# Differential attention with ternary weight preparation: block product for the group scales, W_o summed in PSUM

### Which function is being tuned?

```python
def _L0_attn_ref(x, Wq, Wk, Wv, Wo, lambda_init):      # H, HD, HHD = 16, 128, 64
    q, k, v = (the 16 heads of x @ Wq, x @ Wk, x @ Wv)
    q1, q2, k1, k2 = (halves of q and k along HD)
    attn1 = softmax(causal(q1 @ k1.T * SCALE)); attn2 = softmax(causal(q2 @ k2.T * SCALE))
    out = (attn1 - sigmoid(lambda_init) * attn2) @ v    # heads side by side: b, t, H*HD
    return out @ Wo

def ternary_quant(w_fp32, g=64):
    w = w_fp32.astype(jnp.bfloat16)
    w_g = w.reshape(-1, g)
    scale = jnp.clip(jnp.mean(jnp.abs(w_g), axis=-1, keepdims=True), 1e-08, None)
    q = jnp.clip(jnp.round(w_g / scale), -1, 1)
    w_hat = (q * scale).reshape(w.shape)
    return w + jax.lax.stop_gradient(w_hat - w)
# of w_gate_up (4096 x 512) and w_proj (512 x 2048)

x = x + _L0_attn_ref(_layernorm(x), Wq, Wk, Wv, Wo, lambda_init)
x = x + _L0_ffn_ref(_layernorm(x), w_gate_up, w_proj)   # uses ternary_quant of both
```

### What was edited?

W_gate_up and W_proj are transposed and cut into 24 tiles of 128 x 1024 on the host, so the groups of 64 lie along the partitions. A block product with a constant 128 x 128 matrix (0.5/64 inside a group's block, 0 outside) gives each element its group's mean, in PSUM banks 0 and 1, and ScalarE copies it out. VectorE clips it, quantises and writes straight into the FFN's tiles; the transposes and their copies are gone. Each of the eight rounds does three tiles. The products with W_o add up in banks 4 to 7 over all rounds and are added into x_res once at the end. ScalarE copies the keys out in place of VectorE. The attention and the scores share banks 2 and 3. The first weights are loaded before the layer begins, and each round's one round earlier. GpSimd goes on making the low halves; it also writes the constant matrix. Lines taken out stand in the kernel above and are mostly left out here.

```diff
@@ -1290,128 +1280,136 @@
+    def load(self, sp, i, k):
+        c, d = self.c, self.c.dram
+        if k < 3:
+            src = d[("L0_attn_Wq", "L0_attn_Wk", "L0_attn_Wv")[k]].rearrange("(c p) n -> p c n", p=P)[:, :, i * 2 * HD:(i + 1) * 2 * HD]
+            c.fill(sp, k, self.f[k] + 1 + i, [(c.raw[k].rearrange("p (c n) -> p c n", c=C), src)])
+        else:
+            src = d["L0_attn_Wo"].rearrange("(h p) n -> p h n", p=P)[:, i * 2:i * 2 + 2, :]
+            c.fill(sp, k, self.f[k] + 1 + i, [(c.raw[k].rearrange("p (h n) -> p h n", h=2), src)])
+    def sync_first(self, sp):
+        for k in range(4):
+            self.load(sp, 0, k)
     def sync(self, sp):
-        c, d = self.c, self.c.dram
-        sp.dma_start(self.mask[:, :], d["causal"]).then_inc(self.in_, 16)
+        d, tw = self.c.dram, self.tw
+        sp.dma_start(self.mask[:, :, :], d["causal"].unsqueeze(1).broadcast_to([P, M, S])).then_inc(self.in_, 16)
         sp.dma_start(self.lam[:, 0, :], d["L0_attn_lambda_init"].unsqueeze(0).broadcast_to([P, H])).then_inc(self.in_, 16)
-        ws = [d[n].rearrange("(c p) n -> p c n", p=P) for n in ("L0_attn_Wq", "L0_attn_Wk", "L0_attn_Wv")]
-        wo = d["L0_attn_Wo"].rearrange("(h p) n -> p h n", p=P)
...
-            round_(n, n)
+        for s in range(2):
+            tw.load(sp, s)
+        for k in range(3):
+            self.load(sp, 1, k)
+        for i in range(PAIRS):
+            tw.load(sp, 3 * i + 2)
+            if i < PAIRS - 1:
+                tw.load(sp, 3 * i + 3)
+            if i < PAIRS - 2:
+                self.load(sp, i + 2, 0)
+            if i < PAIRS - 1:
+                tw.load(sp, 3 * i + 4)
+            if i < PAIRS - 2:
+                self.load(sp, i + 2, 1)
+                self.load(sp, i + 2, 2)
+            if i < PAIRS - 1:
+                self.load(sp, i + 1, 3)
...
     def gpsimd(self, pool):
         nc = self.c.nc
         for h in range(2):
             nc.gpsimd.memset(self.a[h][:, :, :], 0.0).then_inc(self.zero, 1)
+        self.tw.gpsimd(pool)
         for k in range(4):
             self.c.split_low(pool, k, self.f[k] + 1)
...
+        for i in range(PAIRS):
+            if i < PAIRS - 1:
                 for k in range(3):
                     self.c.split_low(pool, k, self.f[k] + 2 + i)
...
+            if i:
                 self.c.split_low(pool, 3, self.f[3] + 1 + i)
...
     def scalar(self, act):
...
+        def out_high(i):
             for h in range(2):
...
+                act.wait_ge(self.o_done, 2 * i + h + 1)
+                nc.scalar.copy(self.oh[h][:, :], c.bank[:, 2 + h, :]).then_inc(self.o_hi, 1)
+        def queries(i, h):
+            act.wait_ge(self.proj, 8 * i + h + 1)
+            if i:
+                act.wait_ge(self.s_done, i)
+            nc.scalar.copy(self.q[:, h, :], c.bank[:, h, :]).then_inc(self.q_out, 1)
+        def keys(i, h):
+            act.wait_ge(self.proj, 8 * i + h + 3)
+            if i:
+                act.wait_ge(self.s_done, i)
+            nc.scalar.copy(self.k[:, h, :], c.bank[:, h, :]).then_inc(self.k_out, 1)
+        def values(i, m):
+            act.wait_ge(self.proj, 8 * i + 5 + m)
+            if i:
+                act.wait_ge(self.o_done, 2 * i)
+            nc.scalar.copy(self.v[:, m, :], c.bank[:, m % 2, 0:2 * HD]).then_inc(self.v_out, 1)
+        def exponentials(i, h):
+            act.wait_ge(self.s_sub, 2 * i + h + 1)
+            nc.scalar.activation(self.s[h][:, :, :], self.s[h][:, :, :], ACT.Exp).then_inc(self.e_done, 1)
+        def probabilities(i, h):
+            act.wait_ge(self.at_done, 2 * i + h + 1)
+            nc.scalar.copy(self.at[h][:, :, :], c.bank[:, 2 + h, :].rearrange("p (m q) -> p m q", m=M)).then_inc(self.at_out, 1)
+        for i in range(PAIRS):
+            last = i == PAIRS - 1
+            if i:
+                out_high(i - 1)
+            tw.scalar_cast(act, 3 * i)
+            tw.scalar_abs(act, 3 * i)
+            queries(i, 0)
+            tw.scalar_cast(act, 3 * i + 1)
+            queries(i, 1)
             if not last:
...
+                c.split_high(act, 0, self.f[0] + 2 + i)
+            tw.scalar_abs(act, 3 * i + 1)
+            keys(i, 0)
+            tw.scalar_cast(act, 3 * i + 2)
+            tw.scalar_abs(act, 3 * i + 2)
+            keys(i, 1)
+            if not last:
+                act.wait_ge(self.proj, 8 * i + 4)
+                c.split_high(act, 1, self.f[1] + 2 + i)
+            values(i, 0)
+            values(i, 1)
+            exponentials(i, 0)
+            values(i, 2)
+            exponentials(i, 1)
+            values(i, 3)
+            tw.scalar_wide(act, 3 * i)
+            tw.scalar_sign(act, 3 * i)
             if not last:
                 c.split_high(act, 2, self.f[2] + 2 + i)
...
+            tw.scalar_sign(act, 3 * i + 1)
+            if i:
                 act.wait_ge(self.y_done, M * i)
                 c.split_high(act, 3, self.f[3] + 1 + i)
+            tw.scalar_wide(act, 3 * i + 1)
             for h in range(2):
...
+                probabilities(i, h)
+            tw.scalar_wide(act, 3 * i + 2)
+            tw.scalar_sign(act, 3 * i + 2)
+        out_high(PAIRS - 1)
...
@@ -1422,118 +1420,97 @@
         ch.wait()
         dve.wait_ge(self.zero, 2)
...
+        def out_low(i):
             for h in range(2):
...
+                dve.wait_ge(self.o_hi, 2 * i + h + 1)
+                v.tensor_tensor(self.ol[h][:, :], c.bank[:, 2 + h, :], self.oh[h][:, :].bitcast(F32), ALU.subtract).then_inc(self.o_lo, 1)
+        def softmax(i):
+            dve.wait_ge(self.s_done, i + 1)
+            mask = self.mask[:, :, :].rearrange("p m k -> p (m k)").unsqueeze(1).broadcast_to([P, 2, M * S])
             for h in range(2):
...
+                ch(v.scalar_tensor_tensor(self.s[h][:, :, :].rearrange("p (a m) k -> p a (m k)", a=2), c.bank[:, 2:4, h * M * S:(h + 1) * M * S], A_SCALE,
+                                          mask, ALU.mult, ALU.add))
+            for h in range(2):
+                s, mx = self.s[h], self.mx[h]
+                if h == 0:
+                    ch.wait()
                 ch(v.tensor_reduce(mx[:, :], s[:, :, :], AX.X, ALU.max))
                 ch.wait()
                 v.tensor_tensor(s[:, :, :], s[:, :, :], mx[:, :].unsqueeze(2).broadcast_to([P, 8, S]), ALU.subtract).then_inc(self.s_sub, 1)
             for h in range(2):
...
+                e, r = self.s[h], self.r[h]
                 dve.wait_ge(self.e_done, 2 * i + h + 1)
                 ch(v.tensor_reduce(r[:, 0, :], e[:, :, :], AX.X, ALU.add))
                 ch.wait()
                 ch(v.reciprocal(r[:, 1, :], r[:, 0, :]))
                 ch.wait()
...
+                ch(v.tensor_scalar(r[:, 1, M:2 * M], r[:, 1, M:2 * M], self.lam[:, 2, i * 2 + h:i * 2 + h + 1], None, ALU.mult))
                 ch.wait()
                 ch(v.tensor_tensor(e[:, :, :], e[:, :, :], r[:, 1, :].unsqueeze(2).broadcast_to([P, 8, S]), ALU.mult))
                 ch.wait()
...
+                if i:
                     dve.wait_ge(self.at_done, 2 * i)
                 for p in range(2):
                     rows = slice(p * S, (p + 1) * S)
                     v.tensor_tensor(self.a[h][rows, :, p * S:(p + 1) * S], e[rows, 0:M, :], e[rows, M:2 * M, :], ALU.add).then_inc(self.a_done, 1)
...
+        for i in range(PAIRS):
+            last = i == PAIRS - 1
+            if i:
+                out_low(i - 1)
+                tw.vector_quantise(dve, ch, 3 * i - 2)
+            if i:
+                tw.vector_quantise(dve, ch, 3 * i - 1)
+            softmax(i)
+            tw.vector_quantise(dve, ch, 3 * i)
+        out_low(PAIRS - 1)
+        for s in (3 * PAIRS - 2, 3 * PAIRS - 1):
+            tw.vector_quantise(dve, ch, s)
+        dve.wait_ge(tw.q_ok, tw.STEPS)
+        for m in range(M):
+            dve.wait_ge(self.y_done, M * (PAIRS - 1) + m + 1)
+            v.tensor_tensor(c.x[:, m, :], c.x[:, m, :], c.bank[:, 4 + m, :], ALU.add).then_inc(self.y_add, 1)
     def tensor(self, pe):
...
+        c, nc, tw = self.c, self.c.nc, self.tw
         w = lambda k: (c.wh[k][:, :].rearrange("p (c n) -> p c n", c=C), c.wl[k][:, :].rearrange("p (c n) -> p c n", c=C))
...
+        def project(i):
             pe.wait_ge(self.o_lo, 2 * i + 2)
             pe.wait_ge(c.split_lo[3], self.f[3] + 1 + i)
...
             for m in range(M):
...
                 for h in range(2):
                     o = tuple(t[h][:, m * P:(m + 1) * P] for t in (self.oh, self.ol))
...
+                    ins = mm3(nc, c.bank[:, 4 + m, :], o, tuple(t[:, h * D:(h + 1) * D] for t in (c.wh[3], c.wl[3])),
+                              i == 0 and h == 0, i == PAIRS - 1 and h == 1)
                 ins.then_inc(self.y_done, 1)
...
+        pe.wait_ge(c.ln_lo, M * self.ln.t + M)
+        for i in range(PAIRS):
             for k in range(2):
                 pe.wait_ge(c.split_lo[k], self.f[k] + 1 + i)
                 for h in range(2):
                     if k == 1:
```

(153 more changed lines are left out.)

185 lines of the change are left out of this document (2 added, 183 removed).

### What does the profiler show before the change?

How to read it: one execution, slowest core, us unless ns; L and a number is a source line. 1 busy time by engine, 2 the same in 40 slices (tenths; PEclk the granted TensorE clock), 3 DMA queues, 4 the chain that set the end, 5 groups by cost and what they waited for, 6 DMA issues and landing times.

```text
span 1167.3 us, 14529 instructions
## 1 busy us (share of the span) xinstructions
PE 940.3 (81%) x5393; PEld 729.8 (63%) x5397; DVE 716.8 (61%) x1078; ACT 491.5 (42%) x755; POOL 270.3 (23%) x250
## 2 busy tenths in 40 slices
PE   6887989998967678777778969987348875899996
PEld 5775546786846566666666854354228764788884
DVE  7444665676643797897797547889784535333333
ACT  2455662335533566576574333332223312333331
POOL 2223430003514032032033003454130000122220
PEclk9999999996988788889788979998665556999999
DMA  8512457611232322322320032330300002111110
GB/s 302 213 69 68 151 181 269 242 41 45 86 109 91 110 89 91 126 73 97 121 90 1 19 112 103 108 127 19 146 0 1 1 0 59 53 54 54 54 37 36
DMA packets 50103, 106.51 MB, mean 91 GB/s; under 512 B 6580, under 2 KB 25836, under 8 KB 44926
## 3 DMA queue, kind: packets, MB, share of 16 engines
q1 hardware_dynamic: 49150, 95.13, 23.9%
q0 software_dynamic: 896, 10.62, 2.4%
HBM read 100.49 MB, written 5.24 MB: 91 GB/s over the span
## 4 chain that ended last, share of the span: by engine, by line
PE 56%; DVE 24%; ACT 10%; issue 5%; POOL 3%; DMA 2%; SPq 1%; POOLq 0%; ACTq 0%; DVEq 0%
PE banks L41 8%; PE banks L43 7%; PE banks L42 7%; PE banks L1957 5%; PE banks L2269 2%; DVE tw_sum L1747 2%; PE banks L349 2%; POOL w_low L1888 1%; PE banks L1969 1%; DVE da_a L1464 1%; PE banks L1188 1%; PE banks L1219 1%; PE banks L2236 1%; DVE x_res L1429 1%; DMA w_raw<-in_L_attn_Wk 1%
## 5 line engine op out<-in xcount | busy, mean ns | idle before, releaser
L156 POOL TENSOR_TENSOR w_low<-w_raw,w_high 128x1024 fp32r<-128x1024 f32 (+2 forms) x72 | 127.5, 1781 | 423.9 <-ACT w_high L152 423.7
L152 ACT CAST w_high<-w_raw 128x1024 fp32r<-128x1024 f32 (+2 forms) x74 | 56.5, 780 | 87.4 <-DMA w_raw<-in_L_attn_Wq 47.4
L41 PE MATMUL banks<-da_xT_high,w_high 128*128 128x512 f32 x128 | 57.6, 450 | 28.9 <-ACT da_q L1372 23.3
L2357 POOL TENSOR_TENSOR hf_hl<-hf_h,hf_hh 128x512 fp32r<-128x512 f32 x16 | 20.7, 1291 | 154.6 <-ACT hf_hh L2411 154.6
L42 PE MATMUL banks<-da_xT_low,w_high 128*128 128x512 f32 x128 | 55.7, 435 | 0.0
L43 PE MATMUL banks<-da_xT_high,w_low 128*128 128x512 f32 x128 | 55.0, 430 | 0.0
L41 PE MATMUL banks<-hf_xhh,w_high 128*128 128x512 f32 x128 | 51.6, 403 | 0.0
L41 PEld LDWEIGHTS banks<-da_xT_high,w_high 128*128 128x128 f32 x128 | 27.6, 216 | 37.5 <-issue 31.7
L43 PE MATMUL banks<-hf_xhh,w_low 128*128 128x512 f32 x128 | 50.5, 394 | 0.0
L42 PE MATMUL banks<-hf_xhl,w_high 128*128 128x512 f32 x128 | 50.1, 391 | 0.0
L1957 PE MATMUL banks<-ff_xT_high,tw_guT 128*128 128x512 f16 x128 | 48.5, 379 | 0.0
(11 more groups left out here) (416 smaller groups left out, 2805.8 us busy)
## 6 DMA issues: line engine op xcount, KB each, us to landing
cs_rows<-in_ctx SPq DMA_DIRECT2D x24, 1024.0 KB, 5.0
tw_raw<-in_L_ffn_w_gate_up SPq DMA_DIRECT2D x32, 256.0 KB, 3.6
w_raw<-in_L_xattn_W_o SPq DMA_DIRECT2D x8, 512.0 KB
w_raw<-in_L_attn_Wq SPq DMA_DIRECT2D x8, 512.0 KB
w_raw<-in_L_attn_Wk SPq DMA_DIRECT2D x8, 512.0 KB
w_raw<-in_L_attn_Wv SPq DMA_DIRECT2D x8, 512.0 KB
w_raw<-in_L_attn_Wo SPq DMA_DIRECT2D x8, 512.0 KB
tw_raw<-in_L_ffn_w_proj SPq DMA_DIRECT2D x16, 256.0 KB, 3.7
```

The lines of the kernel that those rows point to most:

```text
L41: nc.tensor.matmul(out, a[0], b[0], start=start, stop=False)
L152: self.nc.scalar.copy(self.wh[k][:, 0:cols], self.raw[k][:, 0:cols]).then_inc(self.split_hi[k], 1)
L156: self.nc.gpsimd.tensor_tensor(self.wl[k][:, 0:cols], self.raw[k][:, 0:cols], self.wh[k][:, 0:cols].bitcast(F32), ALU.subtract).then_inc(s ...
```

### What were the times without the change?

| | before |
|---|---|
| median of 3 runs | 1169.04 us |
| profiled execution, its own time | 1169.32 us |
| span of the profiled execution | 1167.3 us |
| PE (TensorE) busy, whole span | 940.3 us, 81% |
| DVE (VectorE) busy | 716.8 us, 61% |
| ACT (ScalarE) busy | 491.5 us, 42% |
| POOL (GpSimd) busy | 270.3 us, 23% |
| granted clock of TensorE, mean | 0.868 |
| group sums (L1747, DVE), 12 of them | 2.28 us each |
| adds into x_res (L1429, DVE), 32 of them | 0.68 us each |
| turned tiles copied out (L1792 and L1795, ACT) | 1.0 us each |

### Did it help?

The kernel after takes 1118.09 us (median of 4 runs, 1111.55 to 1123.38); the kernel before, timed beside it, 1171.44 us.

A forecast was written before the change was run, and what follows sets the result against it. It took a ring of TensorE, VectorE and ScalarE, with TensorE's two stops, to bound the attention round. Seven periods save 39 us; 5 and 5 us given back leave 29 us; likeliest time 1138 us, range 1115 to 1158.

The forecast's parts named there:

- two stops: In each attention round TensorE stands still 6.13 us until the adds into x_res end and 3.58 us until da_q is copied.
- The transposes, the group sums and seven of eight adds go: In the attention, transposes (1.89 + 1.06 us a round) with copies, VectorE's group sums and seven adds into x_res are removed.
- Six matmuls a round: Work added to TensorE in each attention round: six matmuls with 512 columns, about 1.4 us a round.
- a chain of hand-overs on ScalarE: At the round's end: block product, its copy out on ScalarE, next product in the same banks; 6 us a round.
- 5 us of idle time and 1 us before the scores: TensorE's expected idle time per attention round: 5 us at the hand-overs, 1 us before the scores.
- 28.1 us of TensorE's own work: TensorE's work in an attention round before: 43.7 us less 9.7 of stops, 2.9 of low clock and 3.0 of transposes.
- a round of 36 us: Attention round after: 28.1 + 1.4 + 6 = 35.5 us, and 36 with a little low clock left.
- the half microsecond of low clock allowed for: In the attention round after, a little low clock left, taking the round from 35.5 to 36 us.
- Seven periods of 36 us: From the first round's scores to the last's: 41.6 us a period before, 36 after, 39 us saved over seven.
- The end gives back 10 us: Last round loses 5 us to hand-overs; the end 5 more, as final adds wait for two ternary steps on VectorE.

### Why was the prediction right in the main, with too small a gain?

The main cause of the 53 us (1171.4 to 1118.1 us): before, TensorE, VectorE and ScalarE waited for each other in a ring that ran through the ternary weight preparation, and one round took 43.7 us for about 28 us of TensorE's own work. The change takes that preparation out of the ring: no engine that serves the attention waits for VectorE's group sum or for a turned tile any longer, and TensorE's stops of 6.1 and 3.6 us are gone. What is left is a hand-over of the block products at the round's end, 4.3 us of TensorE. A steady round takes 34.2 us (scores at 528.2 and 562.35 us). With the group sums and the turning left out of the kernel before, it took 1135.8 us: 34 of the 53 us.

The runs on the kernel before show three parts, whose worths do not add up. In the one without sums and turning, copying da_q, the queries, earlier gave nothing (1142.8 us), because ScalarE then stood 7.5 us for weights in flight and TensorE up to 4.7 us behind it. With these weights loaded earlier too it took 1111.8 us, below the kernel after, where TensorE still stands 31 us for block products being copied out. Whether early loads without the earlier da_q would have done the same was not tried. Nor was a fourth part by itself, the keys copied by ScalarE: in both runs with the earlier da_q TensorE stood 11 us in all ahead of the scores, as VectorE copied the keys behind its quantising, and this stop too is absent after the change. In the kernel before with nothing left out the same early loads gave 9.7 us (1160.8 us), the earlier da_q 4 to 6 us (1164.4 us) and the earlier adds none (1174.8 us). This ring is a chain of ordered lists: shorten one wait and the next one takes over. The Trainium skill, "Perfetto Trace Analysis", section "Tensor Engine Instruction (MATMUL, LD_WEIGHTS)", calls ScalarE, VectorE and GpSimd strict first-in first-out. The trace agrees: without sums and turning TensorE still stood up to 5.4 us for a da_q copy that was queued on ScalarE behind a wait for VectorE's scale.

What the prediction said, point by point:

- *TensorE bounds the round with two stops, 6.13 us for the adds into x_res and 3.58 us for da_q, the second because ternary work stands in front of the copy.* The places were right, and both are gone after. The reason for the second was half of it: ScalarE also waited 3.22 us for VectorE's scale ahead of that work, and with the sums and the turning left out the waits for da_q still made up 28.2 us, for 23.3 us. That the adds themselves were the matter would have been wrong: with them moved forward their stop shrank to 1.9 us and the kernel got no faster, and with 28 adds put back into the kernel after it took 1117.9 us, as without them.
- *The transposes, the group sums and seven of eight adds go.* Right. Leaving the sums out of the kernel before gave 24 us (1146.2 us). Put back into the kernel after they cost about 5 us (1123.1 us, not clear of noise), although VectorE was then busy 96% of the time in six rounds; there no engine waits for a tile in the same round.
- *Six matmuls a round and a chain of hand-overs on ScalarE, 5 us of idle time and 1 us before the scores.* Right in kind: TensorE stands 1.10 + 3.21 = 4.3 us for these copies in a steady round, and the trace shows no wait before the scores. 1.7 us of the forecast 6 were not there. This is the term that makes the steady round too long.
- *28.1 us of TensorE's own work, and a round of 36 us.* The steady round is 34.2 us, 1.8 us shorter, and that is the idle time of the point above: 34.2 - 4.3 - 1.4 = 28.5 us are left for TensorE's own work, close to 28.1 and the half microsecond of low clock allowed for. The 28.1 us were not all full clock, as the sum takes them: 16 matmuls of values and probabilities took 3.03 us in that round before and take 3.28 us after, where the same 16 took 2.0 us in rounds that met them at full clock.
- *Seven periods of 36 us.* The rounds save about 21 us more than this makes of them, and here lies the miss. The first period holds no product with W_o (24 matmuls 0.23 us apart, 5.5 us), its 16 matmuls of values ran at full clock (2.05 us), and it took 26.6 us after. Before, it took 42.7 us, and in it ScalarE stood 7.8 us for weights and TensorE 6.3 us for da_q; with the weights loaded earlier it took 38.7 us. 9.4 of the 21 us come from this one period, which the sum took to be like the others, 11.5 from six periods that were 1.9 us shorter than forecast.
- *The late loads.* The prediction did not price them; ScalarE's 47 us of waiting for the queries' weights looked harmless, since TensorE's waits do not name them. Alone they were worth 9.7 us, and about 31 us once the sums, the turning and the late da_q were out of the way. The measured 1118.1 us lies only 3 us above the lower bound of the range, 1115 us.
- *The end gives back 10 us.* 8.3 us measured: 33.0 us from the last scores to the next layer norm for 24.7 us. 4.7 us of them fall in the last round, ahead of the low half of the last output (5 forecast), 3.6 us behind it, where the adds stand behind two ternary tiles (5 forecast).

### What carries over to other kernels?

When engines wait for each other round after round, no stop can be priced alone: moving one operation shows whether the stop goes or wanders, and only the length of the whole cycle counts. Work may fill an engine to 96% and cost little, if nobody waits for its result in the same round (29 us of sums for about 5 us here); much the same work cost nearly its full length (27.4 us of sums for 24 us) where another engine's ordered list waited for it. Price the first and the last period of a pipeline by themselves.

### What did the runs show of the hardware?

VectorE's bf16 operations on 1024 columns take 0.69 us, but some took four times that. Its timeline in the kernel after, then GpSimd's:

```profile
544.27 0.69 DVE L1718 TENSOR_TENSOR tw_abs<-tw_abs,tw_sg 128x1024 bf16<-128x1024 bf16 x1
545.00 2.72 DVE L1720 TENSOR_TENSOR tw_abs<-tw_abs,tw_w 128x1024 bf16<-128x1024 bf16 x1
547.75 2.73 DVE L1722 TENSOR_TENSOR tw_guT<-tw_w,tw_abs 128x1024 bf16<-128x1024 bf16 x1
550.40 0.68 DVE L1426 TENSOR_TENSOR da_ol<-banks,da_oh 128x512 fp32r<-128x512 f32 x1
```

```profile
544.30 5.63 POOL L156 TENSOR_TENSOR w_low<-w_raw,w_high 128x1024 fp32r<-128x1024 f32 x2 [12.00 <-ACT w_high L152]
```

Both operations of 2.7 us start inside GpSimd's two low-half splits, which together take 5.63 us where one alone takes 2.40 us. In the kernel before, the softmax subtraction had met them in the same way (five of 16 took 1.4 to 2.1 us for 0.69 us). The Trainium skill, "SBUF — State Buffer", section "SBUF: two separate sides", describes a port pair shared by VectorE and GpSimd; when an operation of VectorE with two inputs in SBUF meets one of GpSimd that reads SBUF, whoever starts first holds the pair for its whole instruction. The trace agrees: the operation of VectorE that starts just ahead of GpSimd, at 544.27 us, takes its 0.69 us, and the two that start behind it take 2.7 us. No wait of TensorE in the steady rounds of the kernel after follows from it, as no engine waits for these tiles in the round. It can cost time elsewhere. In the kernel before without sums and turning, with da_q and the loads earlier, two operations on 2048 columns took 3.28 and 3.24 us for 1.23 us in one round; the key copies stood behind them, and TensorE waited 5.72 us ahead of the scores, where other rounds had at most 1.65 us.
